# Gated cross-attention with experts: another order of loads, splits and copies in the prologue, and 36 products of ones

**Profile.** One profiled execution on the slowest core, in us unless ns is written; L12 is line 12 of the kernel. 1 busy time (PEld: TensorE's weight loads), 2 busy tenths in 40 slices (PEclk: granted clock), 3 DMA queues, 4 the chain that ended last, 5 costly groups with the idle time before them and its releaser, 6 DMA issues.

```text
span 1909.6 us, 37631 instructions
## 1 busy us (share of the span) xinstructions
PE 1743.4 (91%) x13506; PEld 1427.8 (75%) x13507; DVE 983.4 (51%) x2157; ACT 853.9 (45%) x1485; POOL 1060.3 (56%) x787
## 2 busy tenths in 40 slices
PE   5999999999999999999999863999999999999990
PEld 5777777777777777777777642989999899898880
DVE  3556676666666657666666653243323342433425
ACT  3455445454544544545554440454434453544420
POOL 2345555555555555555555352567465585766764
PEclk9999999999999999999999855999999999999995
DMA  6222222123123222312312203355344364544545
GB/s 202 80 62 66 74 70 95 44 69 104 36 78 95 73 67 69 95 45 69 104 35 80 102 18 131 128 172 197 126 148 153 118 212 159 187 159 149 195 120 179
DMA packets 103422, 208.37 MB, mean 109 GB/s; under 512 B 11344, under 2 KB 62224, under 8 KB 102652
## 3 DMA queue, kind: packets, MB, share of 16 engines
q1 hardware_dynamic: 90364, 173.96, 28.2%
q0 software_dynamic: 10880, 28.34, 4.8%
q10 hardware_dynamic: 2048, 4.33, 0.7%
HBM read 149.03 MB, written 57.54 MB: 108 GB/s over the span
## 4 chain that ended last, share of the span: by engine, by line
PE 77%; DVE 8%; issue 7%; ACT 5%; DMA 2%; POOL 1%; DVEq 0%; POOLq 0%; ACTq 0%; SPq 0%
PE ph L1374 17%; PE py L1387 6%; PE py L1386 6%; PE py L1388 6%; PE psc L474 5%; PE po L489 4%; PE pa L364 4%; PE pa L372 3%; PE pt L509 3%; PE pa L365 3%; PE pa L366 3%; PE pa L374 3%; PE pa L373 3%; PE pm L474 2%; PE pt L422 2%
## 5 line engine op out<-in xcount | busy, mean ns | idle before, releaser
L1536 POOL TENSOR_TENSOR wl<-wraw,wh 128x1024 fp32r<-128x1024 f32 x172 | 409.0, 2399 | 171.4 <-ACT wh L1416 166.9
L688 ACT ACTIVATE prob<-prob,mkey 122x400 f32<-122x400 f32 x384 | 218.1, 620 | 206.9 <-DVE prob L816 206.5
L1471 DVE CAST hh<-ph 128x384 fp32r<-128x384 f32 x176 | 98.2, 558 | 408.5 <-ACT ph L1431 408.5
L1087 POOL TENSOR_TENSOR acc<-prob 122x800 f32<-122x800 f32 x64 | 121.6, 1900 | 317.9 <-ACT prob L688 317.9
L1374 PE MATMUL ph<-xh,wh 128*128 128x384 f32 (+1 forms) x704 | 224.6, 319 | 12.4 <-issue 12.4
L1431 ACT ACTIVATE ph<-ph,b 128x384 f32<-128x384 f32 x176 | 97.6, 554 | 302.2 <-PE ph L1374 302.1
L1374 PE MATMUL ph<-xh,wl 128*128 128x384 f32 (+1 forms) x704 | 224.3, 319 | 0.0
L1374 PE MATMUL ph<-xl,wh 128*128 128x384 f32 (+1 forms) x704 | 223.8, 318 | 0.0
L816 DVE TENSOR_TENSOR prob<-psc,shift 122x400 f32<-122x400 f32 x256 | 134.5, 567 | 157.9 <-PE po L489 150.0
L364 PE MATMUL pa<-ch,wkh 128*128 128x366 f32 x512 | 190.9, 373 | 25.9 <-DVE onesr L998 13.5
L834 DVE CUSTOM_DVE_ANT_0 junk<-pm,mrow 100x732 bf16<-100x732 f32 x128 | 117.9, 921 | 150.4 <-PE psc L447 125.7
(11 more groups left out here) (183 smaller groups left out, 3939.9 us busy)
## 6 DMA issues: line engine op xcount, KB each, us to landing
wraw<-in_W SPq DMA_DIRECT2D x176, 512.0 KB, 4.5
expert_slots<-zero SPq DMA_DIRECT2D x32, 1024.0 KB, 9.7
craw<-in_ctx SPq DMA_DIRECT2D x16, 732.0 KB, 5.7
craw<-in_ctx SPq DMA_DIRECT2D x16, 712.0 KB, 5.4
xr<-expert_slots SPq DMA_DIRECT2D x10, 768.0 KB
expert_slots<-y POOLq DMA_DIRECT2D x7, 768.0 KB, 4.0
xn<-in_x SPq DMA_DIRECT2D x16, 200.0 KB
x<-in_x SPq DMA_DIRECT2D x16, 200.0 KB
```

Source lines behind the costliest of these rows:

```text
L688: act.activation(prob[0:KT, t, :], prob[0:KT, t, :], ACT.Exp, bias=mkey[:, bass.ds(NT * b + t, 1)], scale=SCALE).then_inc(p_ready, 1)
L1536: pool.tensor_tensor(wl[j % RING][:, :, :], wraw[(j // 2) % RAW][:, :, j % 2, :], f32(wh[j % RING][:, :, :]), ALU.subtract).then_inc(e_lo, 1)
```

**Timings so far.**

- time, median of 3 runs: 1912.84 us (1909.44 to 1914.32)
- profiled execution: 1911.13 us
- its span: 1909.6 us
- TensorE matmul busy: 1743.4 us, 91%
- VectorE, ScalarE, GpSimd busy: 51%, 45%, 56%
- share of TensorE in the chain that ended last: 77%
- mean granted TensorE clock: 0.955
- TensorE busy in 0 to 12 us, 12 to 24 us: 0.00 us, 6.40 us
- TensorE busy in 24 to 36 us, 36 to 50 us: 10.06 us, 13.71 us

**Reference program.**

```python
def xattn(q, k, v, mask):                      # q: 16x100x512, k = v = ctx: 16x722x512
    Q = (q @ W_q.T + b_q)                      # 16 heads of 32
    K = (k @ W_k.T + b_k)
    V = (v @ W_v.T + b_v)
    scores = where(mask, -inf, einsum('bhqd,bhkd->bhqk', Q, K) / sqrt(32))
    return einsum('bhqk,bhkd->bhqd', softmax(scores), V) @ W_o.T + b_o
def ffn(x):
    logits = x @ Wr + br                       # 8 experts, top 2, softmax of the two
    h = gelu(einsum('td,edh->eth', x, W1) + b1)
    return einsum('td,te->td', einsum('eth,ehd->etd', h, W2) + b2, weights)
x = x + tanh(g_xattn[0]) * xattn(layernorm(x), ctx, ctx, mask)
x = x + tanh(g_ffn[0]) * ffn(layernorm(x))
```

**Patch.** W_v is loaded into the second value buffer `vv[1]`, which has 128 partitions for it instead of 122, and is requested third, ahead of the constants. W_q goes to `prob` once W_k is split. ScalarE splits W_v before the constants' tanh, and its copies of units stand between its other work, one or two at a time. VectorE sets `ones` first, and TensorE multiplies `ones` with itself 36 times (100x100 results from 128x100 operands, float32) into the bank `po` before its first real product.

```diff
-        vv = [sb(f"vv{i}", [KT, NT, D]) for i in range(2)]
+        vv = [sb(f"vv{i}", [P, NT, D]) for i in range(2)]
...
+        def staged(n):
+            return (vv[1] if n == 1 else prob)[:, :, :].rearrange("p t n -> p (t n)")[:, 0:DC * D]
+
         def sync(sp):
...
             def load_w(n, name):
-                wait(sp, w_lo, n)
-                sp.dma_start(flat[:, 0:DC * D], A[name].rearrange("p c n -> p (c n)")).then_inc(w_in[n], 16)
+                if n > 1:
+                    wait(sp, w_lo, n - 1 if n == 2 else n)
+                sp.dma_start(staged(n), A[name].rearrange("p c n -> p (c n)")).then_inc(w_in[n], 16)
...
             load_w(0, "wk")
             sp.dma_start(craw[:, :, 0:REAL[0]], A["ctx"][0, :, :, 0:REAL[0]]).then_inc(c_in, 16)
+            load_w(1, "wv")
...
             load_x(0)
             load_mask(0)
-            load_w(1, "wv")
             load_w(2, "wq")
...
+            pe.wait_ge(setup_dve, 1)
+            for _ in range(36):
+                pe.matmul(po[0:LQ, 0:LQ], ones[:, 0:LQ], ones[:, 0:LQ], start=True, stop=True)
             pe.wait_ge(w_lo, 1)
             pe.wait_ge(const_in, 16 * NCONST)
-            pe.wait_ge(setup_dve, 1)
...
             split_weight(0, wkh)
             split_ctx(0, 0)
+            split_weight(1, wvh)
             act.wait_ge(const_in, 16 * NCONST)
             act.activation(tg[:, :], gx[:, :], ACT.Tanh).then_inc(setup_act, 1)
-            split_weight(1, wvh)
+            unit(0, 0, 0, 0)
+            unit(0, 0, 1, 0)
             mask_row(0, 0)
-            for k in range(UK):
-                unit(0, 0, k, 0)
+            unit(0, 0, 2, 0)
             ln1_apply(0)
+            unit(0, 0, 3, 0)
             x_hi(0, "pro", 0)
             split_weight(2, wqh)
+            unit(0, 0, UK, 0)
             split_ctx(0, 1)
-            for k in range(UK, UH):
-                unit(0, 0, k, 0)
+            unit(0, 0, UK + 1, 0)
+            unit(0, 0, UK + 2, 0)
...
+            dve.memset(ones[:, :], 1.0).then_inc(setup_dve, 1)
             split_weight(0, wkh, wkl)
-            dve.memset(ones[:, :], 1.0).then_inc(setup_dve, 1)
```

More of the change, by code:

```diff
@@ L254, in attention_phase @@
         N_LN1, N_LN2, N_POW, N_GATE, N_POS, N_NORM, N_QT, N_SUM = 2, 2, 4, 7, 9, 2, 1 + NG, 3
+        def staged(n):
+            return (vv[1] if n == 1 else prob)[:, :, :].rearrange("p t n -> p (t n)")[:, 0:DC * D]
         def sync(sp):
-            flat = prob[:, :, :].rearrange("p t n -> p (t n)")
             def load_w(n, name):
-                wait(sp, w_lo, n)
-                sp.dma_start(flat[:, 0:DC * D], A[name].rearrange("p c n -> p (c n)")).then_inc(w_in[n], 16)
+                if n > 1:
+                    wait(sp, w_lo, n - 1 if n == 2 else n)
+                sp.dma_start(staged(n), A[name].rearrange("p c n -> p (c n)")).then_inc(w_in[n], 16)
             def load_ctx(b, half):
@@ L489, in weigh_values @@
                         last = pe.matmul(po[h * DK:(h + 1) * DK, 0:LQ],
-                                         vv[par][:, t, c * P + h * DK:c * P + (h + 1) * DK],
+                                         vv[par][0:KT, t, c * P + h * DK:c * P + (h + 1) * DK],
                                          prob[0:KT, t, h * LQ:(h + 1) * LQ], start=(t == 0), stop=(t == NT - 1),
@@ L638, in scalar @@
         def scalar(act):
-            raww = prob[:, :, :].rearrange("p t n -> p (t n)")[:, 0:DC * D]
             def split_weight(n, hi):
                 act.wait_ge(w_in[n], 16)
-                act.activation(hi[:, :, :].rearrange("p c n -> p (c n)"), raww, ACT.Copy).then_inc(w_hi, 1)
+                act.activation(hi[:, :, :].rearrange("p c n -> p (c n)"), staged(n), ACT.Copy).then_inc(w_hi, 1)
             def split_ctx(b, half):
@@ L663, in unit @@
                     wait(act, pv_done, NG * (b - 1))
-                    act.activation(vv[par][:, half * HT + k - UK, :], src[0:KT, 0:D], ACT.Copy).then_inc(v_copy, 1)
+                    act.activation(vv[par][0:KT, half * HT + k - UK, :], src[0:KT, 0:D], ACT.Copy).then_inc(v_copy, 1)
             def x_hi(b, kind, nxt):
@@ L799, in vector @@
         def vector(dve):
-            raww = prob[:, :, :].rearrange("p t n -> p (t n)")[:, 0:DC * D]
             def split_weight(n, hi, lo):
                 dve.wait_ge(w_hi, n + 1)
-                dve.tensor_tensor(lo[:, :, :].rearrange("p c n -> p (c n)"), raww,
+                dve.tensor_tensor(lo[:, :, :].rearrange("p c n -> p (c n)"), staged(n),
                                   f32(hi[:, :, :]).rearrange("p c n -> p (c n)"), ALU.subtract).then_inc(w_lo, 1)
```

**Predicted.** The prediction took the first 85 us to be bound by arrivals, not TensorE; 6.1 + 1.5 + 1.5 - 1.3 - 1.2 = 6.6 us off 1912.8 gave 1906 us, 8 times in 10 between 1901.5 and 1911.

**After the run.** Run time stayed within half a per cent, down by 0.49%.

| | before | changed |
|---|---|---|
| time, median | 1913.86 us (6 runs) | 1903.89 us (6 runs, 1900.29 to 1906.67) |
| ratio to before | | 0.9951, 95% interval 0.9934 to 0.9969 |
| span of the profiled execution | 1909.6 us | 1904.6 us |
| first real product of TensorE | 13.48 us | 15.02 us |
| first value product | 32.13 us | 25.66 us |

The account below looks back on a forecast made before the run.

Parts of the forecast that it names:

- Both times in which TensorE stands for ScalarE and VectorE go: First 85 us: TensorE's waits of 4.7 us for a key's low half and 1.4 us for normalised rows vanish, gaining 6.1 us.
- The products after the long stand are no longer slow: After the 4.7 us wait, a dozen TensorE products stepping by 0.31 instead of 0.17 us stop losing some 1.5 us.
- The constants come later: At TensorE's start: W_v's megabyte passes first, so constants let ScalarE go on near 14.8 instead of 12.36 us, losing 1.3.
- The products of ones give back 1.5 of the 2.1 us that slow first products cost: At TensorE's first real products: some fifteen at the slow step lose 2.1 us, of which 1.5 was expected back.
- The next batch's context comes forward less than TensorE and makes it stand longer for a key copy: Later in the prologue: TensorE comes forward more than the 4.93 us context transfer and waits about 1.2 us longer.
- The sum: Prologue total: 6.1 + 1.5 + 1.5 - 1.3 - 1.2 = 6.6 us gained.
- Nearly all of it reaches the end: Later batches are a chain through TensorE, busy 91% of the span, so nearly all 6.6 us should reach the end.
- The rival, near 1920 us: Constants at 17 us or later, ones holding TensorE, clock falling further: near 1920 us; slower by over 0.3% had 0.05.

**Why the prediction was right, and which steps missed.**

The changed kernel was 9.4 us (0.5%) faster. The main cause of the gain is that W_v no longer passes through the shared staging buffer: it is requested earlier, and with it all that SyncE asks for after it. With the loads moved alone, neither copies reordered nor ones multiplied, the steady state (its first product that broadcasts the maxima) began at 60.14 us against 64.97 before, 4.8 of the 6.1 us that the changed kernel gained there, and the kernel took 1905.3 us against 1910.6. With the copies reordered alone it began at 62.97 and the time stayed at 1909.8 against 1910.2. The two shares, 4.8 and 2.0, are from one trace each and add up to more than 6.1.

- **Both times in which TensorE stands for ScalarE and VectorE go (6.1 us).** Right. It had stood 4.7 us for the low part of a key and 1.4 us for the normalised rows; neither is in the trace after. The first belongs mostly to the loads, the second to the order: moving the loads alone left 0.3 of the 4.7 and all of the 1.4; moving the copies alone left 3.8 and nothing.
- **The products after the long stand are no longer slow (1.5 us).** Right, a little small. From 20.0 us to the first value product, at 25.66, every key product steps by 0.17 us; before, a dozen behind the stand stepped by 0.31. From the first real product to the first value product it was 18.65 us before, of which 6.1 were stands and 12.6 work; after, it was 10.6 us, all work. So this term gave 1.9 us.
- **The constants come later (1.3 us lost).** Right. The first real product starts at 15.02 instead of 13.48 us, released by the last of the constants: 1.5 us later.
- **The products of ones give back 1.5 of the 2.1 us that slow first products cost.** Wrong. They gave nothing that shows: they ended at 10.6 us, the granted clock was at 0.50 before the first real product at 15.02, and the first 5.0 us of real products stepped by 0.31 us. Without them that stretch was 3.7 us and the steady state began at the same time, 58.83 against 58.90 us. With 62 of them, ending 0.3 us before the first real product, the slow step was gone and it began at 56.74 us; that kernel took 1901.4 us, too near the others' times to be told from them.
- **The next batch's context comes forward less than TensorE and makes it stand longer for a key copy (1.2 us lost).** Right in its mechanism, too large: the stand before the third key unit of the second half is 0.7 us, against 0.3 before, a loss of 0.4, because this transfer came forward with the projections and kept its length, 5.02 us. What the prediction did not say is that this holds only because the queue ahead was worked off earlier. With W_v left late and the stand taken away by reordering the copies, the first value product came 5.3 us earlier, and then this transfer took 8.79 us and took it all back: 1910.2 us against 1910.6. With the zeros for the experts' slots requested behind it as well, it took 5.52 us and the kernel 1906.7 us against 1910.2.
- **The sum.** 6.6 us were forecast for the prologue and 6.1 found. Measured, the terms are 6.1 for the stands, 1.9 for the slow products, 0 for the ones, 1.5 lost to the constants and 0.4 to the context. That 6.6 came so near to 6.1 is in part luck: 1.5 us too much for the ones is set off by 0.8 too much loss at the context and 0.4 too little for the slow products.
- **Nearly all of it reaches the end.** Right in direction, open in size. The profiled spans differ by 5.0 us and the times by 9.4, with 5.9 to 12.6. Along the run the lead of the changed kernel, read off SyncE's requests for rows of `x`, was 6.1 us at 87.5 us, 4.4 at 367, 6.1 at 980, and at the first expert product 8.6 (1190.41 against 1181.78 us). The mean granted clock is 0.955 in both. With the loads alone the time fell by 7.3 us (4.4 to 9.9) for 4.8 in the prologue. The kernel before also ran 3 us slower beside the changed kernel (median 1913.4 us without the disturbed run) than in its later 40 runs (1910.6 and 1910.2 us), so a part of the 9.4 may be that. The intervals of all seven comparisons, that of the changed kernel and of six variants, hold the gain of their prologues, but in the four kernels that have the early loads the centre lies 1.3 to 3.3 us beyond it. The spans of their profiled executions show no such surplus (1904.0 against 1909.6 us with the loads alone, 5.6 us), so whether a part of it is real stays open.
- **The rival, near 1920 us: the constants land at 17 us or later, the ones hold TensorE past its operands, and the clock falls further in.** None of the three came. ScalarE went on with the constants at 14.95 us and the ones ended 4.4 us before the first real product. The clock did fall between the two, but the stretch of slow first products was 5.0 us against 4.7 in the kernel before, and the mean granted clock of the run stayed at 0.955.

**What to carry to other kernels.**

When a shared staging buffer delays one load, look at what the issuing engine asks for after it: here the DMA engines were idle for 4 us behind one wait, and moving the load was worth more than moving the copies that stood before TensorE. A stand taken away is a gain only if the transfers of the next stage come forward as well: here 5.3 us won at one landmark were lost again at the next. So follow the chain of waits one stage past the repair. Products that are to raise TensorE's clock must reach close to the first real one: of 36 that ended 4.4 us early nothing was left, and with 26 more, ending 0.3 us early, the steady state began 2.2 us sooner. Gaps in between were not tried.

**What the runs showed of the hardware.**

```profile
16.00:18.00 2.00, 2.00 (x9) 2.00 (x8) 0.96 (x3) 0.00 (x0) 0.40 (x2) 1.00 0.77 313
```

- Having been fast before a gap of 4.4 us was no visible help: the slow stretch of real products lasted 5.0 us after the 36 ones and the gap. In the six traces with no ones it lasted 3.1, 3.7, 3.8, 4.5, 4.7 (the kernel before) and 5.7 us. What sets its length within that range stays open, so a difference of 1 us in it between two traces says nothing of their edits.
- A VectorE cast of a 100x128 block took 2.98 us before and 3.13 us after. Both times it ended within 0.1 us of GpSimd's low part of the context (9.57 + 3.78 = 13.35 us after, the cast 10.31 + 3.13 = 13.44). The page "SBUF — State Buffer" of the Trainium skill says under "SBUF: two separate sides" that VectorE, in some of its modes, and GpSimd take a shared pair of ports in turn, each for a whole instruction; these ends agree. No run tested it. In the kernel before, the cast's end is what released TensorE's first product at 13.48 us, within 0.2 us of the low part of the context; in the changed kernel the constants came last, and the cast held only VectorE's low part of W_v, until 13.36 us.
